# A transposed shift in another PSUM bank, and three inverse-root chains on GpSimd instead of VectorE

## The edit

The transposed shift of every batch but the first goes to the bank OP, and its transpose on TensorE waits for the division of batch b - 2 instead of the low part of its transposed heads. `heads_to_columns` waits for the shift of batch 0 alone. The chains (1, 0), (1, 1) and (2, 0) go to GpSimd, with 14 instructions each in place of 11: the first between the two halves of the ternary weights, the second behind them, the third behind the fourth addition of b2. VectorE keeps the `bn_aggr` of each (`spread`); that of (1, 1) now stands ahead of `cross_max(2)`, and that of (2, 0) behind `cross_residual(3)`.

```diff
+        def shift_bank(b):
+            return banks[OP if b else SMALL][0:NH, 0:S]
+        DVE_ROOTS = ((0, 0), (0, 1), (2, 1))
+        POOL_ROOTS = ((1, 0), (1, 1), (2, 0))
...
+            def inverse_root(n, h):                      # on GpSimd
+                cols = slice(HB * h, HB * h + HB)
+                first = 14 * POOL_ROOTS.index((n, h))
+                v = var[:, n, cols]
+                pool.wait_ge(mv_ok, HB * (HALVES * n + h + 1))
+                pool.tensor_scalar(v, mv[:, n, cols, 1], EPS, None, ALU.add).then_inc(proot_ok, 1)
+                pool.wait_ge(proot_ok, first + 1)
+                pool.tensor_scalar(root[:, n, 0, cols].bitcast(I32), v.bitcast(I32), -0.5, float(MAGIC),
+                                   ALU.mult, ALU.add).then_inc(proot_ok, 1)
+                for i in range(3):
+                    y, a, c = root[:, n, i, cols], tmp[:, 0, cols], tmp[:, 1, cols]
+                    done = first + 2 + 4 * i
+                    pool.wait_ge(proot_ok, done)
+                    pool.tensor_tensor(a, y, y, ALU.mult).then_inc(proot_ok, 1)
+                    pool.wait_ge(proot_ok, done + 1)
+                    pool.tensor_tensor(c, a, v, ALU.mult).then_inc(proot_ok, 1)
+                    pool.wait_ge(proot_ok, done + 2)
+                    pool.tensor_scalar(a, c, -0.5, 1.5, ALU.mult, ALU.add).then_inc(proot_ok, 1)
+                    pool.wait_ge(proot_ok, done + 3)
+                    pool.tensor_tensor(root[:, n, i + 1, cols], a, y, ALU.mult).then_inc(proot_ok, 1)
...
             ternary(0)
+            inverse_root(1, 0)
             ternary(1)
-
+            inverse_root(1, 1)
...
                 pool.tensor_tensor(x_s[:, b, :], x1_s[:, b, :], b2_s[:], ALU.add).then_inc(xb2_ok, 1)
+                if b == HB - 1:
+                    inverse_root(2, 0)
...
             def shift_out(b):
-                act.copy(ms_s[0:NH, b % 2, :], banks[SMALL][0:NH, 0:S]).then_inc(hi_ok, 1)
+                act.copy(ms_s[0:NH, b % 2, :], shift_bank(b)).then_inc(hi_ok, 1)
...
             def shift_low(b):
-                dve.tensor_tensor(ms_s[LOW:LOW + NH, b % 2, :], banks[SMALL][0:NH, 0:S], ms_s[0:NH, b % 2, :],
+                dve.tensor_tensor(ms_s[LOW:LOW + NH, b % 2, :], shift_bank(b), ms_s[0:NH, b % 2, :],
                                   ALU.subtract).then_inc(ms_ok, 1)
...
             def a_slot(b):                               # on VectorE
                 row_max(b, 0)
                 if b == B - 2:
-                    root_guess(1, 0)
+                    spread(1, 0)
                 row_max(b, 1)
...
-                if b == B - 2:
-                    newton_step(1, 0, 0)
-                if b == B - 1:
-                    newton_step(1, 0, 2)
...
-                if b == B - 2:
-                    newton_step(1, 0, 1)
...
+            spread(1, 1)
             cross_max(2)
-            root_guess(1, 1)
             context_low(1)
-            newton_step(1, 1, 0)
             cross_reciprocal(2)
-            newton_step(1, 1, 1)
-            newton_step(1, 1, 2)
-            dve.wait_ge(root_ok, 10 * 2 * HALVES)
             norm_rows(4)
...
                 cross_residual(b - 1)
+                if b == HB:
+                    spread(2, 0)
             cross_max(5)
-            root_guess(2, 0)
             norm_rows(7)
             cross_reciprocal(5)
             context_low(4)
-            newton_step(2, 0, 0)
-            newton_step(2, 0, 1)
             cross_residual(4)
...
             cross_max(6)
-            newton_step(2, 0, 2)
             ffn_norm(0)
...
             def heads_to_columns(b):
                 pe.wait_ge(o_ok, b + 1)
-                pe.wait_ge(ms_ok, min(B, b + 2))
+                if b == 0:
+                    pe.wait_ge(ms_ok, 1)
...
             def shift_to_columns(b):
                 pe.wait_ge(max_ok, NG * (b + 1))
-                after(pe, otl_ok, b - 1)
-                pe.transpose(banks[SMALL][0:NH, 0:S], nmax[:, b % 2, :], eye_s[0:S, 0:S]).then_inc(mt_ok, 1)
+                after(pe, o_ok, b - 1)
+                pe.transpose(shift_bank(b), nmax[:, b % 2, :], eye_s[0:S, 0:S]).then_inc(mt_ok, 1)
```

More of the change, by code:

```diff
@@ L209, in build @@
         warm_ok, ones_ok, vones_ok, mask_ok, ovz_ok = sems("warm_ok ones_ok vones_ok mask_ok ovz_ok")
-        st_ok, mv_ok, var_ok, root_ok, xn_ok = sems("st_ok mv_ok var_ok root_ok xn_ok")
+        st_ok, mv_ok, var_ok, root_ok, proot_ok, xn_ok = sems("st_ok mv_ok var_ok root_ok proot_ok xn_ok")
         wh_ok, wl_ok, xnl_ok = sems("wh_ok wl_ok xnl_ok")
@@ L614, in row_stats, with spread, root_guess @@
                 dve.bn_stats(stats[:, n, b, :], (x_s if n == 0 else x1_s)[:, b, :]).then_inc(st_ok, 1)
[L616 to L622, removed]
+            def spread(n, h):
+                dve.wait_ge(st_ok, HB * (HALVES * n + h + 1))
                 for b in range(HB * h, HB * h + HB):
                     dve.bn_aggr(mv[:, n, b, :], stats[:, n, b, :]).then_inc(mv_ok, 1)
-                dve.wait_ge(mv_ok, HB * (call + 1))
+            def root_guess(n, h):
+                spread(n, h)
+                cols = slice(HB * h, HB * h + HB)
+                first = 11 * DVE_ROOTS.index((n, h))
                 v = var[:, n, cols]
-                dve.tensor_scalar(v, mv[:, n, cols, 1], EPS, None, ALU.add).then_inc(var_ok, 1)
-                dve.wait_ge(var_ok, call + 1)
+                dve.wait_ge(mv_ok, HB * (HALVES * n + h + 1))
+                dve.tensor_scalar(v, mv[:, n, cols, 1], EPS, None, ALU.add).then_inc(root_ok, 1)
+                dve.wait_ge(root_ok, first + 1)
                 dve.tensor_scalar(root[:, n, 0, cols].bitcast(I32), v.bitcast(I32), -0.5, float(MAGIC),
@@ L633, in newton_step, with wait_root @@
                 cols = slice(HB * h, HB * h + HB)
-                v, y, done = var[:, n, cols], root[:, n, i, cols], 10 * (HALVES * n + h) + 3 * i
+                v, y, done = var[:, n, cols], root[:, n, i, cols], 11 * DVE_ROOTS.index((n, h)) + 2 + 3 * i
+                dve.wait_ge(root_ok, done)
+                dve.tensor_tensor(tmp[:, 0, cols], y, y, ALU.mult).then_inc(root_ok, 1)
                 dve.wait_ge(root_ok, done + 1)
-                dve.tensor_tensor(tmp[:, 0, cols], y, y, ALU.mult).then_inc(root_ok, 1)
-                dve.wait_ge(root_ok, done + 2)
                 dve.scalar_tensor_tensor(tmp[:, 1, cols], tmp[:, 0, cols], -0.5, v,
                                          ALU.mult, ALU.mult).then_inc(root_ok, 1)
-                dve.wait_ge(root_ok, done + 3)
+                dve.wait_ge(root_ok, done + 2)
                 dve.scalar_tensor_tensor(root[:, n, i + 1, cols], tmp[:, 1, cols], 1.5, y,
                                          ALU.add, ALU.mult).then_inc(root_ok, 1)
+            def wait_root(n, h):
+                if (n, h) in POOL_ROOTS:
+                    dve.wait_ge(proot_ok, 14 * (POOL_ROOTS.index((n, h)) + 1))
+                else:
+                    dve.wait_ge(root_ok, 11 * (DVE_ROOTS.index((n, h)) + 1))
             def inverse_root(n, h):
@@ L647, in inverse_root @@
                     newton_step(n, h, i)
-                dve.wait_ge(root_ok, 10 * (HALVES * n + h + 1))
+                wait_root(n, h)
             def normalize(dst, n, b, signal):
@@ L698, in _ @@
             remainder(0)
-            dve.wait_ge(root_ok, 10 * HALVES)
+            wait_root(0, 1)
             normalize(xn_s[:, 4, :], 0, 4, xn_ok)
@@ L795, in a_slot @@
                 if b == B - 1:
-                    dve.wait_ge(root_ok, 10 * (HALVES + 1))
                     norm_rows(0)
                 shift_low(b)
-                if b == B - 2:
-                    newton_step(1, 0, 1)
             def norm_rows(b):
                 after(dve, xtp_ok, b)
+                wait_root(1, b // HB)
                 normalize(xr_s[:], 1, b, xr_ok)
@@ L831, in ffn_norm @@
             def ffn_norm(b):
-                dve.wait_ge(root_ok, 10 * (2 * HALVES + b // HB + 1))
+                wait_root(2, b // HB)
                 normalize(xn_s[:, b, :], 2, b, xn_ok)
```

## The computation

```python
x = x + self_attention(layernorm(x))                  # 16 heads, sparse mask, w_qkv, w_out
x = x + cross_attention(layernorm(x), ctx, mask)      # one head of 256, Wq, Wk, Wv
x = x + ffn(layernorm(x))                             # ternary(W1), exact gelu, ternary(W2)

def layernorm(x, eps=1e-5):
    return (x - mean(x)) / sqrt(var(x) + eps)

def ternary(w):
    scale = max(mean(abs(w)), 1e-8)
    return clip(round(w / scale), -1, 1)              # value of the forward pass
```

## Baseline

| | us |
|---|---|
| median of 3 runs | 162.95 |
| the profiled execution, device time | 164.15 |
| its span in the profile | 162.4 |
| TensorE busy | 147.8 (91%) |
| VectorE busy | 111.7 (69%) |
| ScalarE busy | 74.4 (46%) |
| GpSimd busy | 66.2 (41%) |

### Its profile

The page is one execution under the profiler, slowest core; times in us unless marked ns, Lnnn a source line. Parts: engine busy times, 40 slices in busy tenths (PEclk is TensorE's granted clock), DMA queues, the critical chain, the costliest instruction groups (busy, mean ns, idle before and its releaser), DMA issues.

```text
span 162.4 us, 3848 instructions
## 1 busy us (share of the span) xinstructions
PE 147.8 (91%) x1441; PEld 125.3 (77%) x1441; DVE 111.7 (69%) x306; ACT 74.4 (46%) x167; POOL 66.2 (41%) x68
## 2 busy tenths in 40 slices
PE   6978989989988989867889999999999999899993
PEld 2436969978967969665777798888988987799793
DVE  0599989975747649497954468865888378747821
ACT  0415656535535454343544542444545978049400
POOL 3343372599300999999997001111011124000000
PEclk9999999999999999999999999999999999999999
DMA  4999726666995797633332000011111000110011
GB/s 137 301 370 370 303 65 179 180 176 170 242 227 134 254 232 184 243 132 129 128 125 112 0 0 4 24 32 30 28 32 30 7 22 0 34 65 21 12 65 65
DMA packets 11882, 19.73 MB, mean 122 GB/s; under 512 B 1972, under 2 KB 8820, under 8 KB 11608
## 3 DMA queue, kind: packets, MB, share of 16 engines
q1 hardware_dynamic: 11128, 18.53, 38.2%
q10 hardware_dynamic: 704, 0.90, 2.0%
q0 software_dynamic: 32, 0.07, 0.1%
HBM read 12.15 MB, written 0.92 MB: 80 GB/s over the span
## 4 chain that ended last, share of the span: by engine, by line
PE 58%; DVE 24%; issue 7%; ACT 4%; DMA 3%; POOL 1%; ACTq 0%; DVEq 0%
PE bank L970 10%; PE bank L986 9%; PE bank L1205 7%; PE bank L1264 6%; PE bank L1059 6%; DVE hl_s L845 4%; PE bank L1248 4%; PE bank L1097 3%; PE bank L1086 3%; DMA x_s<-x 3%; PE bank L1075 2%; DVE rest_s L658 2%; DVE xn_s L651 2%; PE bank L1105 2%; DVE stats L614 2%
## 5 line engine op out<-in xcount | busy, mean ns | idle before, releaser
L483 ACT ACTIVATE pt_s<-bank 112x448 f32<-112x448 f32 x32 | 16.5, 543 | 17.3 <-PE bank L1086 17.3
L409 POOL TENSOR_TENSOR x_s<-x_s,b_s 112x256 f32<-112x256 f32 x8 | 6.0, 746 | 35.2 <-DVE x_s L825 35.2
L745 DVE TENSOR_REDUCE nmax<-bank 112x4 f32<-112x448 f32 x32 | 18.5, 615 | 1.5 <-PE bank L1075 1.5
L351 POOL TENSOR_SCALAR low_s<-w_s,thr 128x512 f32<-128x512 f32 x8 | 12.6, 1569 | 9.3 <-DMA k_st<-part_s 9.3
L614 DVE BATCH_NORM_STATS2 stats<-x_s 112x6 f32<-112x256 f32 x24 | 9.6, 421 | 6.1 <-DMA x_s<-x 5.5
L1059 PE MATMUL bank<-k_st,q_st 96*112 96x112 bf16 x128 | 12.0, 215 | 2.0 <-DVE nmax L745 1.3
L352 POOL TENSOR_SCALAR w_s<-w_s,thr 128x512 f32<-128x512 f32 x8 | 12.6, 1569 | 0.0
L845 DVE TENSOR_TENSOR hl_s<-h_s,hh_s 128x448 fp32r<-128x448 f32 x14 | 9.1, 661 | 5.0 <-ACT hh_s L565 4.8
L367 POOL TENSOR_TENSOR part_s<-rest_s,part_s 128x448 bf16<-128x448 f32 x8 | 8.5, 1060 | 9.4 <-ACT part_s L430 9.3
L1059 PEld LDWEIGHTS bank<-k_st,q_st 96*112 96x112 bf16 x128 | 10.2, 131 | 2.8 <-DVE nmax L745 1.4
L1205 PE MATMUL bank<-p2t_s,ctx_r 125*128 125x112 f32 x96 | 12.0, 275 | 0.0
(11 more groups left out here) (119 smaller groups left out, 367.9 us busy)
## 6 DMA issues: line engine op xcount, KB each, us to landing
ctx_t<-ctx_cols SPq DMA_DIRECT2D x4, 750.0 KB, 17.9
ctx_r<-ctx_rows SPq DMA_DIRECT2D x4, 750.0 KB
w_s<-w_t SPq DMA_DIRECT2D x2, 1024.0 KB, 10.6
q_st<-part_s SPq DMA_DIRECT2D x12, 112.0 KB, 2.3
k_st<-part_s SPq DMA_DIRECT2D x12, 112.0 KB, 2.3
q_st<-part_s SPq DMA_DIRECT2D x6, 224.0 KB, 4.0
k_st<-part_s SPq DMA_DIRECT2D x6, 224.0 KB, 6.3
x_s<-x SPq DMA_DIRECT2D x2, 448.0 KB, 5.9
```

Of the source, the lines that this page charges most:

```text
L351: pool.tensor_scalar(low_s[:, c % 2, :], wf[:, sl], thr[:, 2, i:i + 1], None, ALU.is_lt).then_inc(low_ok, 1)
L483: act.activation(pt_s[:, g, :, :], banks[2 + g % 2][0:S, 0:GH * S].rearrange("p (h s) -> p h s", h=GH), ACT.Exp, scale=DH ** -0.5).then_in ...
L745: dve.tensor_reduce(nmax[:, b % 2, GH * g:GH * g + GH], banks[score_bank(b, g)][0:S, 0:GH * S].rearrange("p (h s) -> p h s", h=GH), AX.X, ...
```

## Expected

The prediction took TensorE to bound the kernel between 54 and 105 us. About 6.7 us of gaps go, about 1.2 us return as a wait for GpSimd: 162.95 - 5.4 = 157.6 us, range 155.9 to 159.6.

## Timing with the edit

New time over old: 0.9657, so faster.

The kernel takes 157.89 us (median of 4 runs, 157.78 to 158.26), against 163.09 us for the kernel before on the same chip (4 runs, 162.85 to 163.45). The ratio is 0.9657, 95% interval 0.9611 to 0.9703: 5.2 us by the medians. The profiled execution of after took 157.95 us with a span of 156.2 us.

The account below looks back on a forecast made before the run.

Parts of the forecast that it names:

- About 6.7 us of gaps go.: TensorE, 54 to 105 us: gaps freed by the transpose in another bank and root arithmetic leaving VectorE, about 6.7 us.
- booked on the shared bank: TensorE before the shift transpose: five waits for VectorE's low-head reads, 4.6 us together, plus an estimated 0.8 us.
- root arithmetic: TensorE in slot 6: one 1.3 us wait for a row maximum behind the root guess on VectorE.
- full with the ternary weights: GpSimd: no spare time beside the weights, whose halves end at 70.5 and 88.3 us before chains are added.
- their second half ends at 93.1 us: GpSimd: the second half of the ternary weights takes 17.8 us, after a first chain from 70.5 to 75.3.
- the second chain waits for it: GpSimd before batch 4: the second chain follows the weights, ends near 97.9 to 98.2 us; only then is batch 4 normalised.
- A step of 0.34 us: GpSimd root chains: one small dependent step costs 0.34 us from start to start (42.67 to 43.01).
- a chain of 4.8 us: GpSimd: a root chain of 14 dependent steps takes about 4.8 us, an estimate.
- the wait was forecast at 1.2 us: Before batch 4: about 1.2 us of the freed gaps return as a wait for GpSimd.
- about 5.4 us earlier: Batch 4's normalisation, begun at 103.61 us before, and everything behind it come about 5.4 us earlier.
- The first chain is done in time: GpSimd: the first chain runs from 70.5 to 75.3 us, about when the faster slots ask for it.
- the third chain has slack: GpSimd: the third root chain has slack; no size was given.

## Looking back

### Why the prediction was right, and where it missed

**The main cause.** Two kinds of gap of TensorE went from the self-attention slots. One is the wait of the shift transpose for the readers of a shared bank. The other is root arithmetic on VectorE that GpSimd's work stretches. The last shift transpose came at 74.80 us instead of 81.78, 7.0 us earlier. With the new bank alone, all roots left on VectorE, it came 3.8 us earlier and the kernel took 160.41 us; with the three chains on GpSimd alone and the old bank, 2.1 us earlier and 162.79 us (the kernel before, beside them: 163.57 us). The parts add up to 5.9 of the 7.0 us, since in slots 6 and 7 either cause fills part of the gap that the other leaves. By the medians the bank alone gives 3.2 us and the roots alone 0.8 us of the whole 5.2. The forecast was 157.6 us (155.9 to 159.6), the measurement 157.89 us.

**"About 6.7 us of gaps go."** Right in kind and in sum: 7.0 us in the traces. The split behind it was not: 5.4 us were booked on the shared bank and 1.3 us on the root arithmetic, but with the new bank alone only 3.8 us went, as TensorE then waited for row maxima in slots 6 and 7 (1.93 us once). There the waits booked on the bank had covered the roots. That 7.0 us shrink to 5.2 us in the medians has two reasons. A wait of 0.6 us came back, and the profiled execution of before took 164.15 us where its median is 162.95, so the trace held some 1.2 us that a usual execution does not. A sum from such a trace has to be marked down; the prediction did not do that.

**GpSimd is "full with the ternary weights", their second half ends at 93.1 us, and the second chain waits for it.** This step failed. The weights ended at 91.54 us, and GpSimd then idled 1.60 us until VectorE had aggregated the statistics. The chain began at 93.14 us, about when it was forecast, but by luck: what it waited for was something else. Batch 4 was late for two other reasons. The chain took 3.9 us on GpSimd, against 2.5 us (94.16 to 96.67) on VectorE in the kernel that kept this one chain there, and so ended 0.34 us later (97.01 us). And it pushed GpSimd's addition of b2 back to 96.96 us, beside the normalisation of batch 4, which took 0.72 us in place of 0.41. In the kernel with that chain back on VectorE, the wait of TensorE was gone and the median was 157.21 us, 0.7 us less.

**A step of 0.34 us, a chain of 4.8 us.** Too large: 0.28 and 3.9 us. The 0.34 us were read from two operations on 128 x 2 values, the first of them behind a pause; the first step of each chain took 0.31 to 0.32 us too, and the others 0.28. Mainly because of this the wait was forecast at 1.2 us and measured at 0.6 us.

**Batch 4 and all behind it come "about 5.4 us earlier".** It came 6.2 us earlier in the traces. These 0.8 us too little were set off, by luck, against the 1.2 us by which the profiled execution of before lay above its median. So the total was nearer than its terms.

**The first chain is done in time, and "the third chain has slack".** Right: the first ended at 73.57 us and the third at 111.37 us, and the rows that need them were normalised from 75.39 and from 113.58 us without a wait for them.

**What was not seen.** The reason why roots on VectorE were so dear in slots 6 and 7. In a kernel with the new bank and all roots on VectorE, with GpSimd held idle during the first chain, the small operations took 0.15 to 0.16 us instead of up to 1.21 us. Slots 6 and 7 then cost 0.75 us more than the usual 5.9 us each, against 3.1 us with GpSimd at work (8.35 and 6.53 us). So some 2.3 of the 3.1 us came from GpSimd's work beside them, and 0.75 us from the operations themselves. That kernel still took 159.85 us, as its ternary weights, some 10 us later, stretched the second chain and TensorE waited 1.3 us there.

The small operations stretched were elementwise ones of VectorE with all operands in SBUF. In the two kernels with the new bank and all roots on VectorE, one of them with GpSimd held, five of seven ended within 0.03 us of a GpSimd operation; two shorter cases (0.47 and 0.62 us) did not. In the first chain of the kernel before, two of five did (1.08 and 0.43 us) and three did not (0.63, 0.48 and 0.63 us). All five exceptions ended 0.70 to 0.71 us after the start of a one-input GpSimd operation of 1.57 us (`tensor_scalar`), well before its end. One operation of the first layernorm did alike in each of the six traces, 0.74 to 0.75 us after the start of a two-input one of 1.41 us. And other small operations kept their 0.16 us inside a GpSimd operation, such as the last two of the first Newton step in the kernel before (72.76 and 72.96 us). Why is not shown.

The Trainium skill ("SBUF — State Buffer", section "Who interferes with whom") says that a VectorE instruction with two SBUF inputs contends with a GpSimd instruction that reads SBUF, and that for a VectorE instruction in a two-port mode whoever issues first keeps the shared port pair for the whole instruction. The traces agree with such a lock in seven of these twelve cases of layernorm 1, such as 1.17 us, ending at 69.50 us beside a GpSimd operation that ended at 69.49 us. In the other five VectorE went on before the GpSimd instruction had ended, and there the measurement decides. The row maxima, whose one input lies in PSUM, stayed at 0.6 us each in every kernel.

**Left open.** Why executions of the kernel before differ by more (162.92 to 164.0 us at full clock, of 13) than those of the change (157.78 to 158.26 us). The ternary weights start when a transfer has landed, at 51.65 to 52.68 us in the traces of the six kernels (52.68 us in that of before), so the small operations may meet GpSimd's differently each time. That fits, but was not tried.

### What to carry to other kernels

When a wait on a shared buffer is taken away, look at what lies just behind it on every engine: the next wait takes part of its place; with the new bank alone, 3.1 us stayed in two slots out of six. Small operations on VectorE beside long elementwise work on GpSimd are dear by what they meet, not by their own length, so move them, or the other work, only with an eye on where they meet next. A chain on the engine with spare time paid here where its consumer had slack; where it was wanted at once, the shorter latency was better (2.5 against 3.9 us). It also delays what stands behind it on that engine, which may then meet another engine's work: that was half of the 0.6 us lost at batch 4.

### What the runs showed of the hardware

- A dependent step on 112 x 4 float32 values took 0.28 us from start to start on GpSimd (operation 0.19 to 0.20 us) and 0.20 us on VectorE (operation 0.15 to 0.16 us). The chain has 14 steps on GpSimd and 11 on VectorE.
- A four-column VectorE operation took up to 1.21 us beside GpSimd's elementwise work on 128 x 512, and the longest (1.08, 1.17 and 1.21 us) ended within 0.03 us of it. Others (0.47 to 0.70 us) ended in its middle, 0.70 to 0.75 us after its start. The 112 x 256 normalisation took 0.41 us alone and 0.72 us beside a GpSimd addition, and ended 0.16 us after it. GpSimd's own steps stayed at 0.19 to 0.23 us in all three chains.
- GpSimd's operation was longer in its turn, by less: one operation on 128 x 512 that began 0.13 us behind a VectorE normalisation (76.33 and 76.20 us, with GpSimd held before) took 1.71 us in place of 1.57, and the normalisation kept its 0.41 us.
